# A decoder layer's hand-over from attention to experts: where the last row tile's epsilon is added and the third sorted tile is placed

### Which function is being tuned?

```python
# x: (4, 512, 512) f32; 16 heads of 128, one shared key and value head; 4 experts chosen by token id
x = x + layernorm(attention(layernorm(layernorm(x))) @ Wout) * g_out    # queries and keys l2-normed, softmax
h = layernorm(x)
e = min(token_id // 6250, 3)
x = x + (silu(h @ ctx[e].T) * (h @ ctx[e].T)) @ ctx[e]   # gate, up and down weights are all ctx
h = layernorm(x)
x = x + bitlinear(gelu(bitlinear(h, w1)), w2)       # int8 activations by row, ternary weights
```

### Which lines change?

For the last row tile (k = 15) VectorE adds epsilon behind each of the two statistics, and GpSimd only takes the power. The row's number is copied ahead of the statistics instead of behind them. The high part is written in two halves, each with its own semaphore, and the products that place it wait for the half that they read. The third sorted tile's last products (eight, of 128 columns) stand behind `up(0)` instead of ahead of it.

```diff
--- before.py
+++ after.py
@@ -170,8 +170,8 @@
         (s_ps, p_exp, p_hi, p_lo, o_ps, o_rd, o_hi, o_lo, out_c, out_cp) = sems(
             "s_ps", "p_exp", "p_hi", "p_lo", "o_ps", "o_rd", "o_hi", "o_lo", "out_c", "out_cp")
 
-        (o_mv, o_rs, o_n, x2, row_id, h_mv, h_rs, h_f, h_hi, h_lo) = sems(
-            "o_mv", "o_rs", "o_n", "x2", "row_id", "h_mv", "h_rs", "h_f",
+        (o_mv, o_rs, o_n, x2, row_id, h_mv, h_rs, h_f, h_half, h_hi, h_lo) = sems(
+            "o_mv", "o_rs", "o_n", "x2", "row_id", "h_mv", "h_rs", "h_f", "h_half",
             "h_hi", "h_lo")
         (w_abs, w_scale, w_set, ctx_hi, ctx_lo, tern_a, tern_c, tern_b) = sems(
             "w_abs", "w_scale", "w_set", "ctx_hi", "ctx_lo", "tern_a", "tern_c", "tern_b")
@@ -814,6 +814,8 @@
 
             def place_pair(i, part):
                 for c in range(DC):
+                    if i == 1 and part == 0 and c % 2 == 0:
+                        pe.wait_ge((h_half, h_hi)[c // 2], (1, TILES)[c // 2])
                     a = (part * DC + c) * P
                     last = nc.tensor.matmul(placed(part, c), hr(TILES - 2 + i)[:, a:a + P], OH[:, i, 0:2 * P], start=False,
                                             stop=i == 1 and c % 2 == 1)
@@ -844,17 +846,17 @@
                 nc.tensor.matmul((QB, OUTB)[part][:, :], same[:, :], HT[:, 2048 + part * 512:2560 + part * 512],
                                  start=True, stop=False)
                 place_third(0, part)
-            pe.wait_ge(h_hi, TILES)
             place_pair(1, 0).then_inc(s_ps, 1)
             pe.wait_ge(h_lo, TILES)
             place_pair(1, 1).then_inc(s_ps, 1)
-            for part in range(2):
-                place_third(1, part).then_inc(s_ps, 1)
             for j in range(MIX):
                 if j < TILES:
                     pe.wait_ge(ht_in[j % 4], (j // 4 + 1) * 16)
                 if j < PAIRS:
                     up(j)
+                if j == 0:
+                    for part in range(2):
+                        place_third(1, part).then_inc(s_ps, 1)
                 if 3 <= j < PAIRS:
                     down(j - 3)
                 if j == PAIRS:
@@ -1311,15 +1313,23 @@
                 if k >= 1:
                     dve.wait_ge(o_mv, k)
                 link(nc.vector.bn_stats(st6[:, 1, :], OS[:, k % 2, :] if k < 12 else outbank(k)))
-                nc.vector.bn_aggr(mvo[:, k % 2, 0:2], st6[:, 1, :]).then_inc(o_mv, 1)
+                aggr = nc.vector.bn_aggr(mvo[:, k % 2, 0:2], st6[:, 1, :])
+                if k == TILES - 1:
+                    link(aggr)
+                    aggr = nc.vector.tensor_scalar(rsot[:, k % 2, 0:1], mvo[:, k % 2, 1:2], OUT_EPS, None, ALU.add)
+                aggr.then_inc(o_mv, 1)
+
+            def row_numbers(k):
+                dve.wait_ge(row_in[k % 2], 16 * (k // 2 + 1))
+                nc.vector.tensor_copy(ROWB[:, k % 2, D:D + 2].bitcast(U32), RT[:, k, :].bitcast(U32)
+                                      ).then_inc(row_id, 1)
 
             def out_rows(k):
                 src, row = OS[:, k % 2, :], ROWB[:, k % 2, 0:D]
                 if k == 0:
                     dve.wait_ge(go_in, 16)
-                dve.wait_ge(row_in[k % 2], 16 * (k // 2 + 1))
-                nc.vector.tensor_copy(ROWB[:, k % 2, D:D + 2].bitcast(U32), RT[:, k, :].bitcast(U32)
-                                      ).then_inc(row_id, 1)
+                if k < TILES - 1:
+                    row_numbers(k)
                 dve.wait_ge(o_mv, k + 1)
                 nc.vector.scalar_tensor_tensor(src, src if k < 12 else outbank(k), mvo[:, k % 2, 0:1], GO[:, :],
                                                ALU.subtract, ALU.mult).then_inc(o_n, 1)
@@ -1331,7 +1341,11 @@
                 if k >= 1:
                     dve.wait_ge(h_mv, k)
                 link(nc.vector.bn_stats(st6[:, 2, :], row))
-                nc.vector.bn_aggr(mvo[:, k % 2, 2:4], st6[:, 2, :]).then_inc(h_mv, 1)
+                aggr = nc.vector.bn_aggr(mvo[:, k % 2, 2:4], st6[:, 2, :])
+                if k == TILES - 1:
+                    link(aggr)
+                    aggr = nc.vector.tensor_scalar(rsot[:, k % 2, 1:2], mvo[:, k % 2, 3:4], EPS, None, ALU.add)
+                aggr.then_inc(h_mv, 1)
 
             def h_norm(k):
                 dve.wait_ge(h_rs, k + 1)
@@ -1348,8 +1362,9 @@
                 dve.wait_ge(h_f, k + 1)
                 dve.wait_ge(h_out, 16 * (min(k, TILES - 2) + 2))
                 dve.wait_ge(h_rs, k + 1)
-                nc.vector.tensor_scalar(hr(k)[:, 0:D], OS[:, k % 2, :], rso[:, k % 2, 1:2], None, ALU.mult
-                                        ).then_inc(h_hi, 1)
+                for a, b, done in ((0, D, h_hi),) if k < TILES - 1 else ((0, D // 2, h_half), (D // 2, D, h_hi)):
+                    nc.vector.tensor_scalar(hr(k)[:, a:b], OS[:, k % 2, a:b], rso[:, k % 2, 1:2], None, ALU.mult
+                                            ).then_inc(done, 1)
 
             def last_low(k):
                 dve.wait_ge(h_hi, k + 1)
@@ -1668,8 +1685,9 @@
             def out_rstd(k, col, ready, eps, done):
                 s = k % 2
                 pool.wait_ge(ready, k + 1)
-                link(nc.gpsimd.tensor_scalar(rsot[:, s, col:col + 1], mvo[:, s, 2 * col + 1:2 * col + 2], 1.0,
-                                             eps, ALU.mult, ALU.add))
+                if k < TILES - 1:
+                    link(nc.gpsimd.tensor_scalar(rsot[:, s, col:col + 1], mvo[:, s, 2 * col + 1:2 * col + 2],
+                                                 1.0, eps, ALU.mult, ALU.add))
                 nc.gpsimd.tensor_tensor(rso[:, s, col:col + 1], rsot[:, s, col:col + 1], half4[:, 0:1],
                                         ALU.pow).then_inc(done, 1)
```

### What does the profiler show before the change?

The page is one execution under the profiler, slowest core; times in us unless marked ns, Lnnn a source line. Parts: engine busy times, 40 slices in busy tenths (PEclk is TensorE's granted clock), DMA queues, the critical chain, the costliest instruction groups (busy, mean ns, idle before and its releaser), DMA issues.

```text
span 944.0 us, 19269 instructions
## 1 busy us (share of the span) xinstructions
PE 916.3 (97%) x6636; PEld 521.2 (55%) x6651; DVE 703.7 (75%) x1543; ACT 617.9 (65%) x1574; POOL 330.3 (35%) x455
## 2 busy tenths in 40 slices
PE   5999999999999999999999999999999999999995
PEld 4466666655656555655665655566544444444442
DVE  6799978787786776787666767688565468877784
ACT  4877777777776756776667675766302269988572
POOL 3577857223342313323232323221052012222222
PEclk9999999999999999999999999999999999999998
DMA  9746546677866554554625344456975998443352
GB/s 247 166 100 127 133 102 106 153 198 182 202 171 165 150 131 110 126 127 109 135 68 132 99 118 98 112 117 149 224 212 131 212 201 169 119 93 95 85 145 68
DMA packets 303680, 131.87 MB, mean 140 GB/s; under 512 B 273184, under 2 KB 277792, under 8 KB 303584
## 3 DMA queue, kind: packets, MB, share of 16 engines
q1 hardware_dynamic: 299504, 117.25, 55.4%
q0 software_dynamic: 4080, 13.39, 4.0%
HBM read 42.76 MB, written 21.51 MB: 68 GB/s over the span
## 4 chain that ended last, share of the span: by engine, by line
PE 84%; DVE 5%; ACT 2%; issue 2%; SPq 1%; POOL 1%; DMA 1%; DVEq 0%; ACTq 0%; POOLq 0%
PE S L262 7%; PE S L260 7%; PE S L261 7%; PE O L641 6%; PE O L645 6%; PE O L643 6%; PE QB L260 6%; PE QB L261 6%; PE QB L262 6%; PE OUTB L261 5%; PE OUTB L262 5%; PE OUTB L260 5%; PE S L770 4%; PE OUTB L804 4%; PE O L740 1%
## 5 line engine op out<-in xcount | busy, mean ns | idle before, releaser
L641 PE MATMUL O<-V,P 128*128 128x129 f16 x1024 | 176.5, 220 | 1.3 <-DVE P L1290 1.2
L645 PE MATMUL O<-V,P 128*128 128x129 f16 x1024 | 176.5, 220 | 0.0
L643 PE MATMUL O<-V,P 128*128 128x128 f16 x1024 | 176.4, 219 | 0.0
L1288 DVE CAST P<-P 128x1024 bf16<-128x1024 f32 x128 | 93.8, 733 | 108.1 <-ACT P L946 108.0
L1290 DVE TENSOR_TENSOR P<-P 128x1024 f16<-128x1024 f32 x128 | 160.8, 1256 | 4.4
L946 ACT ACTIVATE P<-S,cst 128x1024 f32<-128x1024 f32 x128 | 142.6, 1115 | 28.5 <-PE S L262 25.8
L1657 POOL TENSOR_SCALAR qst<-qs 128x4 f32<-128x4 f32 x64 | 14.7, 230 | 340.2 <-ACT junk L929 340.2
L929 ACT ACTIVATE junk<-QB 128x128 bf16<-128x128 f32 x208 | 54.8, 278 | 100.1 <-PE QB L262 100.0
L957 ACT ACTIVATE OTOK<-O,rd 128x128 f16<-128x128 f32 x256 | 80.9, 377 | 43.1 <-DVE rd L1295 42.6
L641 PEld LDWEIGHTS O<-V,P 128*128 128x128 bf16 x1024 | 100.3, 98 | 9.5 <-DVE P L1290 2.3
L643 PEld LDWEIGHTS O<-V,P 128*128 128x128 bf16 x1024 | 100.2, 98 | 7.2
(11 more groups left out here) (282 smaller groups left out, 1991.3 us busy)
## 6 DMA issues: line engine op xcount, KB each, us to landing
SIDE<-in_L_ffn_w_dram SPq DMA_DIRECT2D x64, 256.0 KB, 3.0
OTA<-sorted_rows SPq DMA_DIRECT2D x4, 1028.0 KB, 6.4
OTA<-in_L_attn_Wq_dram SPq DMA_DIRECT2D x4, 1024.0 KB, 7.9
SIDE<-in_L_attn_Wout_dram SPq DMA_DIRECT2D x16, 256.0 KB, 3.0
SIDE<-in_ctx_dram SPq DMA_DIRECT2D x16, 256.0 KB
ctx_split<-SIDE SPq DMA_DIRECT2D x16, 256.0 KB, 2.6
ROWB<-in_x_dram SPq DMA_DIRECT2D x16, 256.0 KB, 3.1
w_tern<-SIDE SPq DMA_DIRECT2D x32, 128.0 KB, 3.0
```

Source lines behind the costliest of these rows:

```text
L641: nc.tensor.matmul(o, ph(g)[:, a:a + P], V[:, b % 2, j, 0:129], start=j == 0, stop=False)
L643: nc.tensor.matmul(o[:, 0:128], ph(g)[:, a:a + P], V[:, b % 2, j, 160:288], start=False, stop=False)
L645: last = nc.tensor.matmul(o, pl(g)[:, a:a + P], V[:, b % 2, j, 0:129], start=False, stop=j == NT - 1)
L1288: nc.vector.tensor_copy(ph(g)[:, cols], P32[:, cols]).then_inc(p_hi, 1)
```

### What were the times without the change?

| what | value |
|---|---|
| median of 3 runs | 949.71 us (947.16 to 951.41) |
| profiled execution | 945.76 us, its span 944.0 us |
| mean granted TensorE clock | 0.997 |
| busy, share of the span | PE 97%, PEld 55%, DVE 75%, ACT 65%, POOL 35% |
| share of the chain that ended last | PE 84%, DVE 5%, ACT 2%, POOL 1% |
| last product of the last row tile ends | 713.45 us |
| first expert product starts | 720.58 us |

### What was predicted before the run?

TensorE was taken to wait for the last row tile's VectorE-GpSimd chain, then run without a gap. Gains and bubble summed to within half a microsecond of zero; centre 949.5 us, slightly under the median, range 947.0 to 951.8.

### What happened to the run time?

About level: a run takes 0.24% more time than it did.

Before, 949.05 us (median of 22 runs); after the change, 950.78 us (median of 22). The ratio is 1.0024, 95% interval 1.0012 to 1.0035: about 2.3 us slower (the medians lie 1.73 us apart). The profile after is of an execution of 953.27 us with a span of 951.5 us.

A forecast was written before the change was run, and what follows sets the result against it.

The forecast's parts named there:

- the new wait itself: ScalarE before the first SiLU: third tile's copy 0.6 us, then table load 1.28 us; SiLU near 725.1 instead of 723.42.
- The bubble: TensorE ahead of the third expert product, waiting for the gating until 726.4 instead of about 726.0: 0.3 to 0.6 us.
- what that wait costs: Price of the late first SiLU: only a TensorE gap of 0.3 to 0.6 us ahead of the third expert product.
- The sum: Earlier placing of the last row tile against TensorE's gap at the third expert product: within half a microsecond of zero.
- the gains on VectorE's chain: Last row tile's normalizations: first epsilon 0.05 us, second 0.0 to 0.3; first expert product 0.1 to 0.3 us sooner, plus 0.44.
- its strongest rival: Late gating delays SyncE's in-order transposes, first down product and a later expert product: 3 us, 952.7 us; no separate chance given.
- VectorE's epsilon: Last row tile: replacement for GpSimd's second epsilon (0.47 us), estimated at 0.15 us from the other small steps.
- the row numbers and the halves: Last row tile: row numbers give nothing; high part placed earlier, but low part decides; second instruction costs about 0.06 us.

### Why the prediction missed

- **Right: the new wait itself.** It was foreseen that ScalarE would copy the third sorted tile only behind the first expert product, so that the SiLU table's load, hidden before, would stand in the way, and the first SiLU would come 1.7 us later. It came 1.94 us later, counted from the start of the last row tile's statistics: 0.6 us of copy and 1.28 us of table load stood directly ahead of it. The Trainium skill ("ScalarE: Activation LUTs", section "What ACT_TABLE_LOAD costs") puts the load itself at about 1283 ns, and adds a drain of about 1380 ns for each switch of tables. The trace agrees on the load; a drain does not show, as the load began 0.01 us behind the copy and the SiLU 0.02 us behind the load. The bubble that followed on TensorE, ahead of the third expert product, was 0.63 us, just over the 0.3 to 0.6 us forecast.
- **Wrong: what that wait costs.** The sum counted only TensorE's gap ahead of the third expert product, 0.3 to 0.6 us, and set the gains on VectorE's chain against it: "within half a microsecond of zero". The kernel took 950.78 us for 949.05, 1.0024 times as long (1.0012 to 1.0035), about 2.3 us, and 2.6 us in the two profiles from the last row tile's statistics on. This is the step that failed: the price of the late SiLU. Its delay does not end with TensorE's gap. The third pair's SiLU was only 1.05 us late, but SyncE's first gated transpose was 1.93 us late, and the next twenty entries of its in-order queue 1.8 to 2.8 us. By the eighth pair the SiLUs were 2.63 us late, and it stayed so to the end. The prediction had named this way as its strongest rival, with 3 us, but gave it no weight in the sum. That 950.78 us lies inside its range of 947.0 to 951.8 us is owed to the width, which came from the spread of three runs; the forecast's centre lay slightly under the time before, and the kernel became slower.
- **The main cause is the third tile's new place, which makes the first SiLU late.** With the third tile moved alone, nothing else of the change, the kernel took 950.24 us, 1.0017 of before (0.9998 to 1.0037); in its profile the first SiLU came 2.1 us later and the end 2.4 us. With the third tile put back and the rest of the change kept, the kernel took 948.67 us, 1.0003 of before (0.9984 to 1.0022). With nothing moved and 2.6 us of idle copies on ScalarE ahead of the table load, it took 950.92 us, 1.0035 of before (1.0009 to 1.0061); the first SiLU came 1.60 us later and the end 1.5 us. Only the last of these is clear of no difference by its times; for the first two the reading leans on one profile each. In the profiles of the changed kernel and of five variants with the same order on SyncE, the end was late by what the landing of the fourth gated transpose was late, within 0.21 us.
- **Wrong, but small: the gains on the chain.** 0.1 to 0.3 us sooner were forecast for the placing of the last row tile's rows, and 0.44 us more for the first expert product, as the third tile's eight products no longer stand ahead of it. It came 0.20 us sooner in all. In the profile the low part was written 0.16 us later (6.37 us behind the statistics' start, 6.21 before). VectorE's epsilon took 0.15 us, as estimated. But the first centring started behind it, 1.14 us behind the statistics' start instead of 0.95, so the next step began 0.11 us later. And GpSimd's second power, now beside VectorE's centring, took 0.86 us, against 0.57 us where it ran alone, so that from the second aggregate to the high part 1.46 us passed, and 1.54 us before. The Trainium skill ("SBUF — State Buffer", section "SBUF: two separate sides") describes a pair of ports that VectorE and GpSimd share under an exclusive lock, held for a whole instruction. The changed kernel's 0.29 us of growth fits that, and so does the kernel before, where GpSimd's second epsilon took 0.47 us beside the centring and its first 0.18 us. But with the same steps and only SyncE's order changed, the power took 0.57 us beside the centring, so no run here shows when it is held up. The halves took 0.62 us for 0.49, where 0.06 us had been counted for the second instruction.
- **Right as far as it was measured: the row numbers and the halves do not matter for the time.** They were tried only together with the epsilon, in the kernel with the third tile put back (0.9984 to 1.0022 of before). That the third tile's eight products on TensorE are moved, not saved, was right too.
- **Open.** Why the loss grows from 1.94 to 2.6 us: the trace shows where, in two row transposes (0.26 and 0.16 us longer) and one landing (0.31 us longer) on SyncE's queue. With the idle copies the end was late by no more than the SiLU, so this may be that execution's. Also open is whether the queue alone carries the delay: in the changed kernel the chain that ended last runs over it, with the idle copies over TensorE. And with two row transposes put ahead of the first gated one, the gated ones took 6.69 us for two instead of 2.5, and nothing was won, though TensorE's clock fell in that profile too. How much of the loss the table load alone makes was not settled either: with a one-column SiLU ahead of the three copies, so that the table was loaded early, the kernel took 950.38 us (0.9982 to 1.0030 of before), and the end was still 1.9 us late.

### What carries over to other kernels?

When work is moved behind another piece on one engine, follow its result to the engine that reads it, and look at what stands next in that engine's program: here a copy that had been done in time kept a table load and the first SiLU waiting behind it. And price a late start by all that waits for it, the in-order queue that it feeds above all, and not only by the gap that it leaves on the busiest engine. Here that gap was 0.63 us, the first gated transpose 1.93 us late and the end 2.6 us.

### What did the runs show of the hardware that was not expected?

- When the transposes of the first sorted row tiles land differs by about 2 us between the eight profiles, against the same point of the program. In three of them GpSimd's scatter of the row tile before the last waited for that until 3.6 to 4.1 us behind the start of the last tile's statistics; in the others it began at 2.0 to 2.7 us. The last power stood behind that scatter.
- In one of these three, with the table loaded ahead of the third copy, TensorE's granted clock fell to 0.66 on average over 5 us from the first expert product on, with single matmuls at 0.63 us instead of 0.38, the lower of its two levels. It had been busy for 1.23 us of the 3 us before; in the kernel before it was busy for 2.34 us of the same stretch, and the clock stayed at 1.00. In the profile with SyncE's order changed it fell to 0.50 over 5.3 us, after TensorE had stood idle for 3.2 us ahead of the first down product.
- Two transposes of gated products took 2.5 us of SyncE's queue in one order and 6.69 us in the other. In every profile one of the first six entries from the first gated transpose on held the queue for 3.7 to 5.3 us, where most transposes took 1.2 to 1.3; with the other order it was another entry.
